# Four row groups' exponents filled at once, in every other step of a token loop

### Which function is being tuned?

```
xz = x @ W_in;  x_ssm, z = split(xz)              # 256 features each
x_conv = silu(conv4(x_ssm) + conv_b)
ssm = x_conv @ W_x                                # B (64), C (64), one step size per token
dt = softplus(ssm[..., -1:] + dt_bias);  A = -exp(A_log)
def step(h, (xt, Bt, Ct, dtt)):                   # one token; h is batch x 256 x 64
    A_bar = exp(A[None] * dtt[:, :, None])
    h = A_bar * h + dtt[:, :, None] * Bt[:, None, :] * xt[:, :, None]
    yt = einsum('bdn,bn->bd', h, Ct)
    return h, yt
y = (scan over 256 tokens) + D * x_conv
return (y * silu(z)) @ W_out
```

### What does the change do?

- Fills come in quads: eight times four matmuls, one from each of the four row groups, into banks 0 to 3. Each bank's first matmul waits until ScalarE has read the bank's previous fill.
- A chunk has eight quads; they are issued in its even steps 0, 2, ... 14. Before, 32 fills in pairs were spread over steps 0 to 14: two pairs in step 0, one pair in each later step. For the first chunk, ahead of the loop, a quad is split into two pairs.
- The step sizes have two places, one for even and one for odd chunks, loaded a chunk earlier; a chunk's first quad waits for all 12 of its DMAs on one semaphore, where the first fills waited for six.
- To make room, C is stored to DRAM once per group and comes back by chunk (`bring_c`), and some small tiles move into buffers that are free in this block. The first memset of the state, which now lies where C was, waits for the stores.

```diff
...
@@ -1163,15 +1163,17 @@
 
         decay = [at("decay", [P, PAIRS, CH // 2, DI, 2], skip=q * PAIRS * CH * DI * 4) for q in range(2)]
         a_stat = at("a_stat", [P, DI // QD, P], BF16)
-        dt_mov = at("dt_mov", [P, PAIRS * CH, DI // QD], BF16)
+        dt_movs = [at(n, [P, PAIRS * CH, DI // QD], BF16) for n in ("dt_mov", "dt_mov2")]
         u_mov = at("u_mov", [P, 2, 2 * SUB, DI], BF16)
         b_stat = at("b_stat", [P, 2, 2 * SUB, P], BF16)
         c_flat = at("c_stat", [P, CH * (P + 1)])
         c_diag = c_flat.rearrange("p (t x) -> p t x", x=P + 1)[:, :, 0:P].rearrange("p t (a e) -> p t a e", e=QUAD)
         c_raw = at("c_raw", [P, PAIRS, SEQ])
         hstate = at("h", [P, 2, PAIRS, DI])
-        gated, gated_t = at("gated", [P, DI]), at("gated_t", [P, HALVES, P])
-        xd_in, zs_in = at("xd_in", [P, DI]), at("zs_in", [P, DI])
+
+        gated, gated_t = normed_t[:, 0:DI], normed_t[:, DI:2 * DI].rearrange("p (h d) -> p h d", h=HALVES)
+        xd_in, zs_in = (normed[:, 2 * n:2 * n + 2, :].rearrange("p a d -> p (a d)") for n in range(2))
+        c_in = y[:, 2, :].rearrange("p (q a t) -> p q a t", q=2, a=PAIRS)
         t_stats = sb("t_stats", [P, 6])
         t_mean = sb("t_mean", [P, 2])
         t_var = sb("t_var", [P, 1])
...
@@ -1183,19 +1185,12 @@
         def both(b, n):
             return bank[:, b:b + 2, :].rearrange("p k c -> p (k c)").rearrange("p (i d) -> p i d", d=n)
 
-        def fills_by(tt):
-
-            return 2 * min(FILLS // 2, -(-FILLS // 2 * (tt + 1) // EARLY))
-
-        def fill_place(f):
-
-            two, n = divmod(f % FILLS, 2)
-            pair_of_groups, kb = divmod(two, FILLS // QD)
-            return 2 * pair_of_groups + n, kb
-
-        def fill_bank(f):
-
-            return f % 4
+
+        QUADS = FILLS // QD
+
+        def quads_by(tt):
+
+            return min(QUADS, tt // 2 + 1)
 
         def padded_head(act, g):
             act.wait_ge(xt_ready, unit_no("a3", g) + 1)
...
@@ -1249,25 +1244,25 @@
                                       xc_t[:, q, h, b * SEQ:(b + 1) * SEQ], start=h == 0, stop=h == 1)
                 m.then_inc(ss["proj_psum"], 1)
 
-            def fill_two(f):
-
-                c = f // FILLS
-                if f == 0:
+            def fill_quad(k):
+
+                c, kb = divmod(k, QUADS)
+                if k == 0:
                     pe.wait_ge(ss["a_moved"], AS_MOVED)
-                for dd in range(8):
-                    for n in range(2):
-                        dg, kb = fill_place(f + n)
-                        if dd == 0:
-                            if kb == 0:
-                                pe.wait_ge(ss[f"dt_in{dg // 2}"], 2 * 16 * PARTS * (c + 1))
-                            if f >= 4:
-                                pe.wait_ge(ss["decay"], f - 3 + n)
-                        rows = slice(QUAD * dg, QUAD * dg + ROWS_K)
-                        m = pe.matmul(bank[:, fill_bank(f + n), dd * 64:(dd + 1) * 64], a_stat[rows, kb * 8 + dd, :],
-                                  dt_mov[rows, :, kb * 8 + dd].rearrange("r (t a) -> r a t", a=PAIRS),
-                                      start=True, stop=True)
-                        if dd == 7:
-                            m.then_inc(ss["arg"], 1)
+                if kb == 0:
+                    pe.wait_ge(ss["dt_in"], QD * 16 * PARTS * (c + 1))
+
+                for of in ((0, 1), (2, 3)) if c == 0 else ((0, 1, 2, 3),):
+                    for dd in range(8):
+                        for dg in of:
+                            if k and dd == 0:
+                                pe.wait_ge(ss["decay"], QD * (k - 1) + dg + 1)
+                            rows = slice(QUAD * dg, QUAD * dg + ROWS_K)
+                            m = pe.matmul(bank[:, dg, dd * 64:(dd + 1) * 64], a_stat[rows, kb * 8 + dd, :],
+                                          dt_movs[c % 2][rows, :, kb * 8 + dd].rearrange("r (t a) -> r a t", a=PAIRS),
+                                          start=True, stop=True)
+                            if dd == 7:
+                                m.then_inc(ss["arg"], 1)
 
             def drive(s_):
 
...
@@ -1332,8 +1327,8 @@
                 if s_:
                     read_out(s_ - 1)
                 if c + 1 < NCH:
-                    for k in range(fills_by(tt - 1) if tt else 0, fills_by(tt), 2):
-                        fill_two((c + 1) * FILLS + k)
+                    for k in range(quads_by(tt - 1) if tt else 0, quads_by(tt)):
+                        fill_quad((c + 1) * QUADS + k)
                 if s_ + 1 < SEQ:
                     drive(s_ + 1)
                 if c and tt == 4:
...
@@ -1387,19 +1382,18 @@
                     act.activation(dt_parts[:, q, part * TILES:(part + 1) * TILES, :], left.rearrange("p (i d) -> p i d", d=DI), ACT.Copy)\
                        .then_inc(ss["dt_round"], 1)
 
-            def decays(f):
-                c, k = divmod(f, FILLS)
-                act.wait_ge(ss["arg"], f + 1)
-                if k == 0:
+            def decays(k, dg):
+                c, kb = divmod(k, QUADS)
+                act.wait_ge(ss["arg"], QD * k + dg + 1)
+                if kb == 0 and dg == 0:
                     if c >= 2:
                         act.wait_ge(ss["h"], 2 * CH * (c - 1))
                     else:
                         for q in range(2):
                             act.wait_ge(ss[f"st_u{q}" if c else f"st{q}"], 16 * (PARTS if c else STORES) * 2)
-                dg, kb = fill_place(f)
-                k8 = dg * (FILLS // QD) + kb
+                k8 = dg * QUADS + kb
                 to = decay[c % 2].rearrange("p a t d u -> p (a t) (d u)")[:, :, 16 * k8:16 * (k8 + 1)].rearrange("p x (d u) -> p x d u", u=2)
-                act.activation(to, bank[:, fill_bank(f), :].rearrange("p (d x u) -> p x d u", d=8, u=2), ACT.Exp).then_inc(ss["decay"], 1)
+                act.activation(to, bank[:, dg, :].rearrange("p (d x u) -> p x d u", d=8, u=2), ACT.Exp).then_inc(ss["decay"], 1)
 
             def take_turned(c):
                 act.wait_ge(ss["gt_psum"], c + 1)
...
@@ -1446,12 +1442,13 @@
 
             def readers(c, half):
                 lo = 8 * half
+                if half == 0:
+                    pool.wait_ge(ss["c_in"], 16 * (c + 1))
                 for b in range(PAIR):
                     n = slice(b * N_STATE, (b + 1) * N_STATE)
-                    at_ = c * CH + lo
                     if c or half or b:
                         pool.wait_ge(ss["cs"], 4 * c + 2 * half + b)
-                    pool.tensor_copy(c_diag[n, lo:lo + 8, :, b * CH], c_raw[n, :, at_:at_ + 8].rearrange("p a t -> p t a"))\
+                    pool.tensor_copy(c_diag[n, lo:lo + 8, :, b * CH], c_in[n, c % 2, :, lo:lo + 8].rearrange("p a t -> p t a"))\
                         .then_inc(ss["cs"], 1)
 
             def finish(c):
...
@@ -1552,6 +1549,9 @@
 
             dve.wait_ge(ss["proj_psum"], projected(GROUPS - 1, "c"))
             dve.wait_ge(ss["in_psum"], in_psum(GROUPS - 1, "z1"))
+            for n in range(2):
+
+                dve.wait_ge(ss[f"st{n}"], 16 * STORES * 2)
             dve.memset(hstate[:, 1, :, :], 0.0).then_inc(ss["chain"], 1)
             dve.wait_ge(ss["chain"], CHAIN * GROUPS + 1)
 
...
@@ -1640,11 +1640,12 @@
 
             def bring_dt(c, dg):
                 if c:
-                    sp.wait_ge(ss["arg"], FILLS * (c - 1) + 16 * (dg // 2 + 1))
+
+                    sp.wait_ge(ss["arg"], QD * QUADS * (c - 1) + QD)
                 for i in range(PARTS):
                     lo = QUAD * dg + 6 * i
-                    sp.dma_start(dt_mov[lo:lo + 6, :, :], dtp_scr[:, :, c * CH:(c + 1) * CH, :, dg * 64:(dg + 1) * 64].rearrange("j b t a d -> (j b) (t a) d"))\
-                      .then_inc(ss[f"dt_in{dg // 2}"], 16)
+                    sp.dma_start(dt_movs[c % 2][lo:lo + 6, :, :], dtp_scr[:, :, c * CH:(c + 1) * CH, :, dg * 64:(dg + 1) * 64].rearrange("j b t a d -> (j b) (t a) d"))\
+                      .then_inc(ss["dt_in"], 16)
 
             sp.wait_ge(steps["f2"], GROUPS * STEPS["f2"])
             rows = xs_scr.rearrange("(g t p) d -> g p t d", t=TILES, p=P)
...
@@ -1655,6 +1656,8 @@
                 tiles_of = lambda scr: scr[g * GT:(g + 1) * GT, :].rearrange("(t p) d -> p t d", p=P)
                 sp.wait_ge(ss["in_act"], in_psum(g, "z1"))
                 sp.dma_start(tiles_of(zs_scr), zs[:, q, :, :]).then_inc(done, 16)
+                sp.wait_ge(ss["c_raw"], g + 1)
+                sp.dma_start(c_scr[g], c_raw[:, g, :]).then_inc(done, 16)
                 sp.wait_ge(ss["sp_vec"], softplus(g, "xd"))
                 sp.dma_start(tiles_of(xd_scr), xd[:, q, :, :]).then_inc(done, 16)
                 sp.wait_ge(ss["b_round"], PARTS * (g + 1))
...
@@ -1692,12 +1695,18 @@
                                  .to_broadcast([PARTS, 6, 2 * SUB * P]))\
                       .then_inc(to, 16)
 
+            def bring_c(c):
+                if c:
```

(30 more changed lines are left out.)

### What did one profiled run look like?

How to read it: one execution, slowest core, us unless ns; L and a number is a source line. 1 busy time by engine, 2 the same in 40 slices (tenths; PEclk the granted TensorE clock), 3 DMA queues, 4 the chain that set the end, 5 groups by cost and what they waited for, 6 DMA issues and landing times.

```text
span 2285.3 us, 41622 instructions
## 1 busy us (share of the span) xinstructions
PE 1997.3 (87%) x15732; PEld 1258.9 (55%) x15732; DVE 1430.2 (63%) x3744; ACT 897.7 (39%) x1526; POOL 190.5 (8%) x203
## 2 busy tenths in 40 slices
PE   4899897878876777899998549999999999979997
PEld 3577674555554555577675335444444444337776
DVE  5646446666576554332325739999999999943332
ACT  2444333444432343434433544444444444223332
POOL 1400000000001000000002410001001000000000
PEclk8899997888987888899999755555555555569999
DMA  5000021221202223000001541112111211200000
GB/s 179 1 1 0 0 61 40 61 61 23 84 0 61 62 61 66 23 1 0 0 1 49 150 86 43 41 44 45 41 47 40 48 42 43 79 31 5 5 5 5
DMA packets 172384, 93.33 MB, mean 41 GB/s; under 512 B 89312, under 2 KB 166032, under 8 KB 171408
## 3 DMA queue, kind: packets, MB, share of 16 engines
q1 hardware_dynamic: 171432, 91.08, 16.2%
q10 hardware_dynamic: 816, 0.39, 0.1%
HBM read 68.09 MB, written 22.96 MB: 40 GB/s over the span
## 4 chain that ended last, share of the span: by engine, by line
PE 47%; issue 26%; DVE 17%; DMA 5%; SPq 3%; POOL 2%; ACT 1%; DVEq 0%; POOLq 0%; ACTq 0%
PE bank L876 11%; PE bank L859 9%; PE bank L1296 6%; PE bank L1266 5%; DVE arena L1576 4%; PE bank L1282 4%; DVE arena L1569 3%; DVE arena L539 3%; DMA arena<-k_scr 2%; DMA arena<-arena 2%; PE bank L506 2%; PE bank L621 1%; SPq L778 1%; PE bank L1216 1%; PE bank L574 1%
## 5 line engine op out<-in xcount | busy, mean ns | idle before, releaser
L876 PEld LDWEIGHTS bank<-arena 128*128 128x128 f32 x3520 | 422.1, 198 | 56.6 <-issue 39.2
L876 PE MATMUL bank<-arena 128*128 128x128 f32 x3520 | 428.4, 282 | 16.1 <-DVE y L1094 14.5
L1402 ACT ACTIVATE arena<-bank 128x512 f32<-128x512 f32 x512 | 275.5, 596 | 372.0 <-PE bank L1266 371.5
L859 PE MATMUL bank<-normed_t,arena 128*128 128x512 f32 x896 | 412.3, 609 | 5.5 <-DVE arena L1023 4.4
L1569 DVE TENSOR_TENSOR arena<-arena 128x512 f32<-128x512 f32 x512 | 328.0, 681 | 37.5 <-ACT arena L1402 27.6
L1091 DVE SCALAR_TENSOR_TENSOR y<-bank,gates,y 128x128 f32<-128x128 f32 x480 | 135.1, 344 | 330.3 <-PE bank L876 327.9
L1576 DVE TENSOR_TENSOR arena<-bank,arena 128x512 f32<-128x512 f32 x512 | 328.0, 681 | 18.1 <-PE bank L1282 15.7
L1266 PEld LDWEIGHTS bank<-arena 18*128 18x128 bf16 x4096 | 200.6, 115 | 227.9 <-ACT arena L1402 150.1
L1266 PE MATMUL bank<-arena 18*128 18x64 bf16 x4096 | 264.5, 281 | 42.4 <-DMA arena<-dtp_scr 41.4
L1296 PE MATMUL bank<-arena 128*32 128x256 f32 x2048 | 276.8, 634 | 0.8 <-DVE arena L1576 0.8
L859 PEld LDWEIGHTS bank<-normed_t,arena 128*128 128x128 f32 x896 | 168.1, 195 | 187.7 <-issue 177.5
(11 more groups left out here) (282 smaller groups left out, 1940.5 us busy)
## 6 DMA issues: line engine op xcount, KB each, us to landing
arena<-q_scr SPq DMA_DIRECT2D x48, 192.0 KB
arena<-k_scr SPq DMA_DIRECT2D x48, 192.0 KB
arena<-dtp_scr SPq DMA_DIRECT2D x192, 48.0 KB
arena<-up_scr SPq DMA_DIRECT2D x128, 72.0 KB
arena<-bp_scr SPq DMA_DIRECT2D x128, 36.0 KB
arena<-in_f_up SPq DMA_DIRECT2D x2, 2048.0 KB
arena<-in_f_down SPq DMA_DIRECT2D x2, 2048.0 KB
q_scr<-arena SPq DMA_DIRECT2D x8, 384.0 KB, 2.5
```

What stands on the lines that cost most here:

```text
L859: pe.matmul(bank[:, u % 4, :], up[:, u * P:(u + 1) * P], normed_t[:, :], start=True, stop=True)\
L876: m = pe.matmul(bank[:, 4 + i % 2, t_ * D:(t_ + 1) * D], hidden(k, i, f, slice(t_ * P, (t_ + 1) * P)), down[:, (h0 + f) * D:(h0 + f + 1) * ...
L1402: act.activation(to, bank[:, fill_bank(f), :].rearrange("p (d x u) -> p x d u", d=8, u=2), ACT.Exp).then_inc(ss["decay"], 1)
```

### How long did it take before?

| what | us |
|---|---|
| time before, median of 3 runs (2277.98 to 2286.63) | 2284.3 |
| profiled execution, its own time | 2287.12 |
| profiled execution, span of the profile | 2285.3 |
| in 45 us of the token loop (1435 to 1480): TensorE busy | 44.65 |
| the same: VectorE busy | 43.75 |
| the same: ScalarE busy | 19.65 |
| the same: share of full clock granted to TensorE | 0.50 |

### What was expected?

VectorE was taken to set the token loop's pace, with TensorE at half clock just beside it. From 2284.3 us, minus 20 in the loop, plus 5 at its start, came about 2270 us, range 2260 to 2297.

### Faster or slower?

The kernel now needs 3.5% more time.

The changed kernel takes 2361.69 us (median of 4 runs, 2352.07 to 2370.54) against 2281.14 us for the kernel before on the same chip (4 runs). The ratio is 1.0353, with a 95% interval from 1.0296 to 1.0411: slower by about 80 us, where about 14 us less was forecast.

A forecast was written before the change was run, and what follows sets the result against it.

The forecast's parts named there:

- The gain forecast for the loop: Token loop: less fill time on TensorE frees most of 1.4 us in each of 15 chunks, about 20 us.
- the 0.39 us wait in a chunk's first step: VectorE waits 0.39 us for the input term where two pairs of fills share one step; forecast to vanish.
- the 0.69 us wait about the eighth step: VectorE waits 0.69 us for the read-out where the previous chunk's projection is squeezed in; a light step would follow.
- The price at the loop's start: Fills for the second chunk wait for all 12 step-size loads, not the first six, behind a C load: about 5 us.
- The other side that was named: Quad's 32 loads no faster than 29 in 1.54 us: 0.39 us wait per filled step, about 2320 us; slower 0.22.

### Why was the prediction wrong?

**The main cause.** The change made the first fill of each chunk wait for all 12 step-size loads, and six of the 12 were issued only as that chunk began, behind drive loads in the same DMA queue that wait for the end of the chunk before. VectorE lost 92.6 us in 14 waits of up to 7.2 us. With those six loads issued one place earlier and nothing else changed, the kernel took 2271.3 us instead of 2361.7; with nothing but a wait for all 12 loads added, the kernel before took 2390.5 us in its one run.

**The step that failed.** The prediction saw that all 12 loads must now land where six had been enough, and priced it at 5 us, once, at the loop's start. For the later chunks it put nothing, and gave no reason: the second place lets the loads be issued a chunk earlier, but their place in the queue's order stayed the same. All 12 must land in every chunk, and the trace of the kernel before showed the second six issued at 1482.24, when the chunk's first fill began at 1482.42 and VectorE's first product at 1483.14. They took 4.97 us to issue, and the DMA engines were busy until about 1489. So a delay of 6 to 7 us in each of 14 chunks could have been estimated there. The missing term measured 92.6 us, 6.6 us a chunk; the time lies more than 60 us above the range because of it.

**The gain forecast for the loop, about 20 us.** The mechanism held, as the kernel with the six loads issued one place earlier shows: four row groups load 32 weights in the 0.78 us that two take for 16, the 0.39 us wait in a chunk's first step goes, and the 0.69 us wait about the eighth step shrinks to 0.29. A chunk takes 40.23 us instead of 41.39, that is 1.16 us less, in 14 chunks 16 us. The size was somewhat high: 1.4 us in 15 chunks was forecast, as an amount that VectorE's idle time allowed. That reading was wrong. In front of VectorE's two lines the kernel before idles 55.6 us; the prediction took off the 27.6 us of wait for the first decays, but not the 10.25 us of wait in the loop's second step. What is left is 17.8 us, some 1.2 us a chunk.

**The price at the loop's start, about 5 us.** Counted from the scan's first convolution, VectorE's second pair of additions starts 4.9 us later in the changed kernel and 5.9 us later with early loads, so the size held. Where it falls was not foreseen. Of it, 3.7 us pass ahead of the loop (127.4 us from the first convolution to the first product, against 123.7), because the first fill of the scan also waits for all 12 of its loads: with that wait alone added, the kernel before needed 127.0 us there. The wait in the second step itself grew by only 1.2 to 2.2 us (11.42 us in the changed kernel and 12.41 with early loads, against 10.25). A gain of 16 us and a price of 5 to 6 us make about the 2271.3 us of the kernel with early loads. That this lies next to 2270 is in part luck, since the gain was put some 4 us too high and the kernel before took 2282.6 us beside it and not 2284.3; and it is not the kernel that was forecast.

**The other side that was named was the wrong one.** The prediction's slow case was that a quad's weight loads run no faster than two pairs in a row, at 1.54 us, with 0.39 us of wait in each filled step and some 2320 us. The quads ran at 0.78 us. And even with early loads and the quads taken apart into two pairs, the 32 weight loads took 1.22 us, VectorE had no wait for its input term behind the loop's start, and the loop took only 6.7 us more. The 1.54 us were those of two pairs on the same two row groups. The Trainium skill, in "TensorE: Matmul & The Clock Gate", section "The mechanism", says that a weight load overlaps matmuls in flight only when its row group differs; the traces agree, with 1.00 us for 28 loads of two pairs on four groups and 1.54 us for 29 of two pairs on two.

### What carries over to other kernels?

When a change widens a wait, from some of a set of transfers to all of them, look up in the queue's timeline when the last of the set is issued, and do so in a steady stage, not only at the start. The queue here issued in its program's order: in the changed kernel, six loads whose own condition had been met by a quad that began at 1446.40 were issued at 1485.93, directly behind loads that waited for the chunk's last drive. A second buffer, which allows an earlier load, brought nothing until the load was also put earlier in that order. Where a price is taken from two pieces of work in a row, check that they use the same part of the engine as the pieces in question will.

### What was not expected of the hardware?

Issuing adds up when small loads stand in a row in one queue: in the changed kernel, six loads of 48 KB took 4.5 us to issue, about 0.75 us each, and the fill that needed them began 2.6 us after the last was issued, 7.1 us after the first issue began. The Trainium skill, in "DMA: Bandwidth & Descriptors", section "Issuing engines are not separate DMA queues", calls the time that the sequencer takes to initiate a DMA usually small beside the DMA itself. For a single load the trace has 0.75 us of issue beside those 2.6 us; for the six in a row, issuing was the larger part of the wait.

TensorE's granted clock stayed at 0.50, the 1.2 GHz level, through nearly all of the loop in both kernels (0.50 to 0.54 in stretches of 45 and 50 us). It did so with TensorE busy for 44.65 of 45 us before, and for 35.17 in the same 45 us (1435 to 1480) after.
